# Layer 2 of a graph network: a batch's eight weighed groups summed two per step in four steps instead of one per step in eight

## The chip, the cores and the metric

The kernel runs on one core of one Trainium2 chip. The metric is the device time of one execution in microseconds (us), and lower is better. A core has TensorE (PE, matrix products; its weight loads are told apart as PEld), VectorE (DVE), ScalarE (ACT), GpSimd (POOL, which here mostly issues gathers) and SyncE (SP, which issues plain loads). Each engine works through a list of its own in order, and the lists wait for one another by semaphores.

## The reference, cut to what matters

Four graph layers over 6250 nodes of 128 features and 106,250 edges sorted by destination. The change is in layer 2, a graph attention with 4 heads of 32 features:

```python
h_l = (features @ weight_l).reshape(num_nodes, HEADS, OUT_F)
h_r = (features @ weight_r).reshape(num_nodes, HEADS, OUT_F)
x_i = h_l[tgt]; x_j = h_r[src]
e = jnp.sum(jax.nn.leaky_relu(x_i + x_j, NEG_SLOPE) * att, axis=-1)
seg_max = jax.ops.segment_max(e, tgt, num_segments=num_nodes)
exp_e = jnp.exp(e - seg_max[tgt])
seg_sum = jax.ops.segment_sum(exp_e, tgt, num_segments=num_nodes)
alpha = exp_e / jnp.clip(seg_sum[tgt], 1e-16)
out = jax.ops.segment_sum(x_j * alpha[..., None], tgt, num_segments=num_nodes)
```

## The kernel before, in words

The edges are cut into tiles of 128 and groups of 4 tiles (`GT`), 208 groups in all. When the destinations are sorted, as here, layer 2 runs fused: `steps` unrolls 16 steps (`TURN`) into a loop body, and each engine has its own `fused_step`. Step s brings in group s and, 13 steps later (`LAG`), sums it up:

- POOL issues four indirect gathers, which bring the 4 x 128 source rows of group s into slot s % 16 of a ring (slots 0 to 3 lie in `G`, 4 to 15 in `HT`). Before it writes into a slot it waits until the group that held it, s - 16, is summed (`s_agg`, L880).
- PE adds the destination's rows and the gathered rows in PSUM (L2379, L2382: "the edge sums"), ACT multiplies them by the slope (L1172), DVE takes the larger of both (L1899, "leaky"), and one step later PE takes the product with the attention vector (L2390, "the logits").
- Every 8 steps (`BATCH`) the softmax of a batch of 8 groups is worked out: its gates on DVE at step 9 of a batch's count (L1916 to L1919), PE transposes (L2400) and two scans (L1926, L1927) at 10, the exponential on ACT and more scans with a reciprocal (L1934 to L1942) at 11, a transpose of the shares (L2407) at 12.
- From step 13 the batch's groups are summed. For group a DVE makes a one-hot matrix of its destinations (L1889) in one of two places of `OH`, and multiplies the slot by the shares (L1894). PE multiplies both into one of two PSUM banks, a % 2 (L2415, "the sum"). DVE adds the bank to the accumulator `ACC` one step later (L1906, "the add"). The semaphores are `s_ohg` and `s_wgt` (one-hot and weighed slot ready), `s_agg` (sum done) and `s_aad` (add done, the bank is free).

So before, each step in the steady part has one sum: group s - 13. Order within a step on PE: edge sums of s, logits of s - 1, the batch's transposes, the sum. Order on DVE: one-hot and weighing, leaky of s, the add, then the batch's softmax work. Both orders are the order in which `fused_step` is written.

Of the kernel before, what the change touches and what calls it, by code (L numbers as in the profile page):

```python
# [26 lines left out]
P = 128  # L27
# [39 lines left out]
def build(nc, x, src, dst, edge_attr, g0_w1, g0_b1, g0_w2, g0_b2, g0_eps, g1_w1, g1_b1, g1_w2, g1_b2,  # L67
# [4 lines left out]
    GROUPS = ITERS * RING  # L72
# [39 lines left out]
    TURN = 16  # L112
    LOOPS = GROUPS // TURN
    LAG = 13
    BATCH = 8
# [12 lines left out]
    with ctx:  # L128
# [25 lines left out]
        ACC, DEG = AD[:, 0, :], AD[:, 1, :]  # L154
# [311 lines left out]
        def steps(eng, body, final, starts=lambda i: None, peel=0):  # L466

            here = starts(0)
            for s in range(TURN):
                body(0, s, here)  # L470
            with eng.Fori(1, LOOPS - peel) as i:
                here = starts(i)
                for s in range(TURN):
                    body(i, s, here)
            for i in range(LOOPS - peel, LOOPS + 1):
                here = starts(i)
                for s in range(min(TURN, final - i * TURN)):
                    body(i, s, here)

        def within(i, s, back):  # L480

            return not isinstance(i, int) or 0 <= i * TURN + s - back < GROUPS

        def batch_at(i, s, offset):

            if (s - offset) % BATCH:
                return None
            b = i * 2 + (s - offset) // BATCH
            return b if not isinstance(i, int) or 0 <= b < BATCHES else None

        def group_starts(which, first, n):

            return nc.values_load_multi_w_load_instructions(
                GWIN[0:1, bass.ds(first, n)], engines=[which], min_val=0, max_val=N,
                skip_runtime_bounds_check_because="a window starts at a destination, or at N in the padding")[1]
# [776 lines left out]
        def _(dve):  # L1272
# [352 lines left out]
            def add_bias_block(n, b):  # L1625
                xb = X[:, bass.ds(b, 1), :]
                nc.vector.tensor_tensor(xb, xb, rows[:, n:n + 1, :], ALU.add)
# [146 lines left out]
            for c in range(CHUNKS):  # L1774
                n0 = c * CB * P
                w = min(CB * P, N - n0)
# [104 lines left out]
            per_batch = 9  # L1881

            def fused_step(i, s, starts):
                if within(i, s, LAG):
                    a, par = s - LAG, (s - LAG) % 2
                    if within(i, s, LAG + 2):
                        dve.wait_ge(s_agg, i * TURN + (a - 1))
                    where = LD[:, bass.ds(i * (TURN * GT) + a * GT, GT)].unsqueeze(2).to_broadcast([P, GT, P])
                    nc.vector.tensor_tensor(OH[:, par * GT:(par + 1) * GT, :], iota_b, where, ALU.is_equal).then_inc(s_ohg, 1)  # L1889
                    if a % BATCH == 0:  # L1890
                        dve.wait_ge(s_sharec, i * 2 + (a // BATCH + 1))
                    mine = ring(a % TURN).rearrange("p k (h f) -> p (k h) f", h=HEADS)
                    share = AL[:, a // BATCH % 2, (a % BATCH) * GT:(a % BATCH + 1) * GT, :].rearrange("p k h -> p (k h)").unsqueeze(2).to_broadcast([P, GT * HEADS, HF])
                    nc.vector.tensor_tensor(mine, mine, share, ALU.mult).then_inc(s_wgt, 1)  # L1894
                if within(i, s, 0):
                    par = s % 2
                    dve.wait_ge(s_slope, i * TURN + (s + 1))
                    m = MSG[:, par * GT:(par + 1) * GT, :].rearrange("p k f -> p (k f)")
                    nc.vector.tensor_tensor(m, m, PS[:, 2 + par, :], ALU.max).then_inc(s_lk, 1)  # L1899
                if within(i, s, LAG + 1):  # L1900
                    a = s - LAG - 1
                    dve.wait_ge(s_agg, i * TURN + (a + 1))
                    if within(i, s, LAG + 2):
                        dve.wait_ge(s_aad, i * TURN + a)
                    w = ACC[:, bass.ds(starts[s if not isinstance(i, int) or i > 0 else a], P)]
                    nc.vector.tensor_tensor(w, w, PS[:, a % 2, 0:P], ALU.add).then_inc(s_aad, 1)  # L1906
                if within(i, s, 0) and s % RING == 0:
                    add_bias_block(1, i * (TURN // RING) + s // RING)

                b = batch_at(i, s, LAG - 4)  # L1910
                if b is not None:
                    par = (s - (LAG - 4)) // BATCH % 2
                    slices.at(b, per_batch)
                    loads = i + ((s - (LAG - 4)) // BATCH // 2 + 1)
                    dve.wait_ge(s_line2[par], loads * 16)
                    slices.link(nc.vector.tensor_tensor(FRESH, LINE[par][:, 1:SPAN3 + 2], LINE[par][:, 0:SPAN3 + 1], ALU.not_equal))  # L1916
                    nc.vector.tensor_scalar(SAME, FRESH, -1.0, 1.0, ALU.mult, ALU.add).then_inc(s_gate, 1)
                    dve.wait_ge(s_gate, b + 1)
                    slices.link(nc.vector.tensor_scalar(FRESH, FRESH, -BIG, None, ALU.mult))  # L1919
                b = batch_at(i, s, LAG - 3)  # L1920
                if b is not None:
                    slices.at(b, per_batch)
                    slices.n = slices.n + 2
                    dve.wait_ge(s_slice, b + 1)
                    logits = PS[:, 6, 0:SPAN3]
                    slices.link(nc.vector.tensor_tensor_scan(RUN, FRESH[:, 0:SPAN3], logits, -BIG, ALU.add, ALU.max))  # L1926
                    slices.link(nc.vector.tensor_tensor_scan(TOP[:, ::-1], FRESH[:, 1:SPAN3 + 1][:, ::-1], RUN[:, ::-1], -BIG, ALU.add, ALU.max))  # L1927
                    nc.vector.tensor_tensor(EXPS, logits, TOP, ALU.subtract).then_inc(s_shift, 1)
                b = batch_at(i, s, LAG - 2)
                if b is not None:  # L1930
                    slices.at(b, per_batch)
                    slices.n = slices.n + 4
                    dve.wait_ge(s_exps, b + 1)
                    slices.link(nc.vector.tensor_tensor_scan(RUN, SAME[:, 0:SPAN3], EXPS, 0.0, ALU.mult, ALU.add))  # L1934
                    slices.link(nc.vector.tensor_tensor_scan(TOP[:, P:SPAN3][:, ::-1], FRESH[:, P + 1:SPAN3 + 1][:, ::-1], RUN[:, P:SPAN3][:, ::-1],
                                                             -BIG, ALU.add, ALU.max))
                    here = TOP[:, P:2 * P]
                    slices.link(nc.vector.tensor_scalar(here, here, 1e-16, None, ALU.max))
                    slices.link(nc.vector.reciprocal(here, here))
                    if not isinstance(b, int) or b >= 1:  # L1940
                        dve.wait_ge(s_sharet, b)
                    slices.link(nc.vector.tensor_tensor(SHARES, EXPS[:, P:2 * P], here, ALU.mult))  # L1942
                    dve.sem_inc(s_share, 1)

            def fused():
                nc.vector.memset(LOGITS[:, 0:1, :], 0.0)
                nc.vector.memset(ACC, 0.0).then_inc(s_az, 1)
                dve.wait_ge(s_az, 1)

                def starts(i):  # L1950
                    if not isinstance(i, int):
                        return group_starts(mybir.EngineType.DVE, i * TURN - (LAG + 1), TURN)
                    return group_starts(mybir.EngineType.DVE, max(0, i * TURN - (LAG + 1)), 2 if i == 0 else LAG + 1)
                steps(dve, fused_step, GROUPS + LAG + 1, starts)

            def layer2(grouped):
# [43 lines left out]
        def _(pe):  # L2000
# [369 lines left out]
            def fused_step(i, s, _):  # L2370
                par = s % 2
# [31 lines left out]
                if b is not None:  # L2403
# [1 line left out]
                    if not isinstance(b, int) or b >= 1:  # L2405
                        pe.wait_ge(s_sharec, b)
                    nc.tensor.transpose(PS[:, 7, 0:P], SHARES, ident[:]).then_inc(s_sharet, 1)  # L2407
                if within(i, s, LAG):
                    a = s - LAG
                    pe.wait_ge(s_ohg, i * TURN + (a + 1))  # L2410
                    pe.wait_ge(s_wgt, i * TURN + (a + 1))
                    if within(i, s, LAG + 2):
                        pe.wait_ge(s_aad, i * TURN + (a - 1))
                    for k in range(GT):
                        last = nc.tensor.matmul(PS[:, a % 2, 0:P], ring(a % TURN)[:, k, :], OH[:, (a % 2) * GT + k, :], start=k == 0, stop=k == GT - 1)  # L2415
                    last.then_inc(s_agg, 1)

            def fused():
                steps(pe, fused_step, GROUPS + LAG)
                pe.wait_ge(s_aad, GROUPS)  # L2420
# [53 lines left out]
```

## Time and profile before

| | |
|---|---|
| median of 3 runs | 3337.64 us (3337.43 to 3347.34) |
| the profiled execution | 3330.53 us, of which the span in the trace is 3328.8 us |
| layer 2's fused part | about 1740 to 2869 us of the span |
| busy shares over the whole span | PE 81%, POOL 67%, DVE 52%, ACT 34% |

The profile is one execution. Its page says how busy each engine was and how long an instruction of each line took; the trace behind it can be asked for a timeline of any stretch. Times "from the span's start" are used below as places.

### The profile page before, as it was taken

The numbers are of one execution on the slowest core, as the hardware profiler recorded it, in microseconds if no ns is written. First come the engines' busy times: TensorE is split into PE (matmuls) and PEld (weight loads), VectorE is DVE, ScalarE is ACT, GpSimd is POOL, SyncE is SP. The second block draws the span as 40 slices with busy tenths as digits, with TensorE's granted clock in tenths as the row PEclk, the third lists the DMA queues.
The fourth block names the chain that finished last, engine by engine and source line by source line (L and its number), as shares of the span: only waits on it lengthen the run. The fifth ranks groups of instructions, "written<-read, shape, count | busy, mean of one in ns | idle before, by whom it ended". The sixth has DMA issues, their size and how long they took to land.

```text
span 3328.8 us, 64929 instructions
## 1 busy us (share of the span) xinstructions
PE 2704.9 (81%) x18251; PEld 2281.1 (69%) x18252; DVE 1714.4 (52%) x3646; ACT 1140.9 (34%) x2717; POOL 2230.9 (67%) x2209
## 2 busy tenths in 40 slices
PE   6878788888788759999777787887778787589996
PEld 2667666776667648988566666766666666579885
DVE  6666666666666654333414555555555555632113
ACT  3433333333333351000444444344444443320003
POOL 3777777777777717777027777777777777077771
PEclk8988998889998979999879989799998989689998
DMA  5455455555455536777045444344444444177772
GB/s 140 132 148 154 149 148 148 155 149 148 148 154 149 147 90 189 214 211 208 12 117 133 116 114 117 107 116 116 114 117 115 117 116 109 42 200 213 208 205 75
DMA packets 429185, 462.59 MB, mean 139 GB/s; under 512 B 52956, under 2 KB 357302, under 8 KB 429110
## 3 DMA queue, kind: packets, MB, share of 16 engines
q1 hardware_dynamic: 347334, 262.74, 27.8%
q0 software_dynamic: 69888, 143.27, 17.4%
q10 hardware_dynamic: 11888, 55.64, 4.4%
q8 instruction: 39, 0.64, 0.1%
q14 instruction: 36, 0.29, 0.0%
HBM read 385.80 MB, written 75.65 MB: 139 GB/s over the span
## 4 chain that ended last, share of the span: by engine, by line
POOL 18%; PE 13%; issue 12%; DMA 5%; DVE 2%; ACT 2%; DVEq 0%; POOLq 0%; ACTq 0%; SPq 0%
POOL HT L887 12%; POOL G L887 3%; POOL G L843 2%; DMA G<-table,IDX 2%; PE PS L2210 2%; PE PS L2211 2%; PE PS L2212 2%; DMA HT<-table,IDX 2%; PE PS L2415 1%; PE PS L2197 1%; PE PS L2379 1%; PE PS L2382 1%; PE PS L2390 1%; PE PS L2269 1%; ACT H L946 1%
## 5 line engine op out<-in xcount | busy, mean ns | idle before, releaser
L822 POOL DMA_INDIRECT G<-table,IDX x832 | 847.5, 1019 | 286.6 <-issue 255.6
L887 POOL DMA_INDIRECT HT<-table,IDX x624 | 635.7, 1019 | 214.7 <-issue 200.0
L843 POOL DMA_INDIRECT G<-table,IDX x520 | 520.7, 1001 | 315.0 <-issue 297.7
L2135 PE MATMUL PS<-EL 128*128 128x196 bf16 x2176 | 431.1, 361 | 113.7 <-DVE EL L1652 113.2
L2210 PE MATMUL PS<-HT,EL 128*128 128x256 bf16 x1666 | 454.9, 273 | 0.2
L2211 PE MATMUL PS<-HT,H 128*128 128x256 bf16 x1666 | 454.9, 273 | 0.0
L2212 PE MATMUL PS<-HT,H 128*128 128x256 bf16 x1666 | 454.8, 273 | 0.0
L2103 PE MATMUL PS<-OH,MSG 128*128 128x128 f32 x1664 | 373.5, 310 | 99.2 <-issue 51.4
L2135 PEld LDWEIGHTS PS<-EL 128*128 x2176 | 299.9, 145 | 202.7 <-issue 170.2
L1040 ACT CAST HT<-PS 128x392 bf16<-128x392 f32 x544 | 264.5, 486 | 456.4 <-PE PS L2135 450.2
L2379 PE MATMUL PS<-OH,EA 128*128 128x512 f32 x416 | 268.2, 732 | 187.4 <-DMA HT<-table,IDX 133.9
L2103 PEld LDWEIGHTS PS<-OH,MSG 128*128 128x128 f32 x1664 | 295.8, 220 | 136.4 <-issue 121.7
L2105 PE MATMUL PS<-OH,ones 128*128 128x128 f32 x1664 | 362.8, 304 | 0.0
L1899 DVE TENSOR_TENSOR MSG<-MSG,PS 128x512 f32<-128x512 f32 x208 | 142.7, 686 | 424.3 <-ACT MSG L1172 423.6
L887 POOL DMA_INDIRECT G<-table,IDX x208 | 209.3, 1006 | 183.8 <-issue 180.2
L1636 DVE TENSOR_TENSOR MSG<-G,EA 128x512 f32<-128x512 f32 x208 | 144.0, 692 | 344.0 <-issue 204.6
L2105 PEld LDWEIGHTS PS<-OH,ones 128*128 128x128 f32 x1664 | 293.2, 220 | 0.0
L1710 DVE TENSOR_TENSOR AD<-AD,PS 128x128 f32 x130 | 37.5, 289 | 475.7 <-PE PS L2197 475.7
L1652 DVE TENSOR_TENSOR EL<-iota_key,HT 128x784 bf16<-128x784 bf16 x544 | 276.5, 559 | 0.0
L2382 PEld LDWEIGHTS PS<-ident,HT 128*128 128x128 f32 x1248 | 192.5, 221 | 92.6 <-issue 92.6
L1172 ACT ACTIVATE MSG<-PS 128x512 f32<-128x512 f32 x208 | 124.2, 597 | 367.8 <-PE PS L2382 367.8
L1074 ACT CAST IDX<-SRC 128x4 int32 (+1 forms) x130 | 24.2, 193 | 577.0 <-DMA G<-table,IDX 577.0
(232 smaller groups left out, 4639.7 us busy)
## 6 DMA issues: line engine op xcount, KB each, us to landing
HT<-counts SPq DMA_DIRECT2D x238, 448.0 KB
counts<-HT ACTq DMA_DIRECT2D x68, 784.0 KB, 3.8
EA<-dst_line SPq DMA_DIRECT2D x208, 256.0 KB
EA<-in_edge_attr_dram SPq DMA_DIRECT2D x207, 256.0 KB
G<-table,IDX POOLq DMA_INDIRECT x1560
EA<-hl_table SPq DMA_DIRECT2D x208, 64.0 KB
table<-H SPq DMA_DIRECT2D x39, 256.0 KB, 2.3
HT<-table,IDX POOLq DMA_INDIRECT x624
```

The costliest lines, as they stand in the source:

```text
L822: nc.gpsimd.indirect_dma_start(G[:, slot, :], None, (table[0], table[2])[n], bass.IndirectOffsetOnAxis(IDX[:, slot:slot + 1], 0)).then_inc ...
L843: nc.gpsimd.indirect_dma_start(G[:, slot, :], None, which, bass.IndirectOffsetOnAxis(IDX[:, slot:slot + 1], 0)).then_inc(s_gathb[q], 16)
L887: nc.gpsimd.indirect_dma_start(ring(s)[:, k, :], None, table[2], bass.IndirectOffsetOnAxis(IDX[:, at:at + 1], 0)).then_inc(s_gath[s % RING ...
L1040: nc.scalar.copy(STAGE[:, cc % 2, :, pair * 2 * DW:(pair + 1) * 2 * DW].rearrange("p b (w d) -> p b w d", w=2), PS[:, 4 + pair % 4, 0:2 * ...
L1652: nc.vector.tensor_tensor(KEY[:, pair % 4], iota_key[:], here, ALU.is_equal).then_inc(s_key, 1)
L2103: last = nc.tensor.matmul(PS[:, 2 * b, to], buf[:, at + k, :], OH[:, q * GT + k, :], start=first, stop=final)
L2105: last = nc.tensor.matmul(PS[:, 2 * b + 1, to], ones[:], OH[:, q * GT + k, :], start=first, stop=final)
L2135: last = nc.tensor.matmul(to, rows_here, KEY[:, pair % 4, :, 2 * w + k], start=k == 0, stop=k == 1)
L2210: nc.tensor.matmul(to, HI[:, b, :], here, start=b == 0, stop=False)
L2211: nc.tensor.matmul(to, HB[:, b, 0, :], here, start=False, stop=False)
L2212: last = nc.tensor.matmul(to, HB[:, b, 1, :], here, start=False, stop=b == NB - 1)
L2379: nc.tensor.matmul(PS[:, 2 + par, :], EA[:, q, :], OHT[:, par * GT:(par + 1) * GT, :].rearrange("p k f -> p (k f)"), start=True, stop=False)
```

## The change

A new helper `pair_at` gives the groups that belong to a step: in the first four steps of a batch's turn two groups each (0 and 1, 2 and 3, 4 and 5, 6 and 7), in the other four none. It replaces the condition "group s - LAG" in three places: DVE's one-hots and weighing, DVE's adds (still one step later) and PE's sums. A batch's sums so stand in steps 13 to 16 of its count and no sum in 17 to 20. The two places for one-hots and the two PSUM banks stay, and with them the waits: a one-hot of group a waits for the sum of a - 2, and the sum of a for the add of a - 2. The addresses at which the adds write are read into registers for the groups from i * 16 - 12 on instead of i * 16 - 14.

```diff
+        def pair_at(i, s, offset):
+
+            turn = (s - offset) % BATCH
+            if turn >= BATCH // 2:
+                return []
+            a = s - offset - turn + 2 * turn
+            return [a + k for k in range(2) if not isinstance(i, int) or 0 <= i * TURN + a + k < GROUPS]
...
             def fused_step(i, s, starts):
-                if within(i, s, LAG):
-                    a, par = s - LAG, (s - LAG) % 2
-                    if within(i, s, LAG + 2):
+                for a in pair_at(i, s, LAG):
+                    par = a % 2
+                    if within(i, a, 2):
                         dve.wait_ge(s_agg, i * TURN + (a - 1))
...
-                if within(i, s, LAG + 1):
-                    a = s - LAG - 1
+                for a in pair_at(i, s, LAG + 1):
                     dve.wait_ge(s_agg, i * TURN + (a + 1))
-                    if within(i, s, LAG + 2):
+                    if within(i, a, 1):
                         dve.wait_ge(s_aad, i * TURN + a)
-                    w = ACC[:, bass.ds(starts[s if not isinstance(i, int) or i > 0 else a], P)]
+                    w = ACC[:, bass.ds(starts[a + (12 if not isinstance(i, int) or i > 0 else 0)], P)]
                     nc.vector.tensor_tensor(w, w, PS[:, a % 2, 0:P], ALU.add).then_inc(s_aad, 1)
...
-                        return group_starts(mybir.EngineType.DVE, i * TURN - (LAG + 1), TURN)
-                    return group_starts(mybir.EngineType.DVE, max(0, i * TURN - (LAG + 1)), 2 if i == 0 else LAG + 1)
+                        return group_starts(mybir.EngineType.DVE, i * TURN - 12, TURN)
+                    return group_starts(mybir.EngineType.DVE, max(0, i * TURN - 12), 4 if i == 0 else 12)
...
-                if within(i, s, LAG):
-                    a = s - LAG
+                for a in pair_at(i, s, LAG):
                     pe.wait_ge(s_ohg, i * TURN + (a + 1))
                     pe.wait_ge(s_wgt, i * TURN + (a + 1))
-                    if within(i, s, LAG + 2):
+                    if within(i, a, 2):
                         pe.wait_ge(s_aad, i * TURN + (a - 1))
```

PE's list before, at the end of the loop body: the second step of a batch's summing (group 1 of a batch). The wait named chain_ends_transposed_or_group_sums_added is `s_aad`; rows_weighed is `s_wgt`, sum_onehots_ready is `s_ohg`, leaky_ready is `s_lk`.

```order
L2379 MATMUL PS<-OH,EA 128x512 [waits gathered_2,leaky_ready,windows_loaded_2,transposed_onehots_copied]
L2382 MATMUL PS<-ident,HT 128x128 x4
L2388 REGISTER_ALU [waits leaky_ready]
L2390 MATMUL PS<-att,MSG 128x4 [waits logits_copied]
L2390 MATMUL PS<-att,MSG 128x4 x3
L2415 MATMUL PS<-OH,G 128x128 [waits chain_ends_transposed_or_group_sums_added,scan_input_copied_or_rows_weighed,onehots_transposed_or_sum_onehots_ready]
L2415 MATMUL PS<-OH,G 128x128 x3
```

The same step of PE now (L2386, L2389, L2397 and L2421 are L2379, L2382, L2390 and L2415 of before). In it stand the sums of groups 2 and 3.

```order
L2386 MATMUL PS<-OH,EA 128x512 [waits gathered_2,leaky_ready,windows_loaded_2,transposed_onehots_copied]
L2389 MATMUL PS<-ident,HT 128x128 x4
L2395 REGISTER_ALU [waits leaky_ready]
L2397 MATMUL PS<-att,MSG 128x4 [waits logits_copied]
L2397 MATMUL PS<-att,MSG 128x4 x3
L2421 MATMUL PS<-OH,G 128x128 [waits chain_ends_transposed_or_group_sums_added,scan_input_copied_or_rows_weighed,onehots_transposed_or_sum_onehots_ready]
L2421 MATMUL PS<-OH,G 128x128 x3
L2421 MATMUL PS<-OH,G 128x128 [waits chain_ends_transposed_or_group_sums_added,scan_input_copied_or_rows_weighed,onehots_transposed_or_sum_onehots_ready]
L2421 MATMUL PS<-OH,G 128x128 x3
```

The add for which the first of these sums waits, that of group 0, is now the one that DVE does in the same step; before, the sum in this step (group 1) waited for no add of its own batch. DVE's list now for the same step (L1897, L1902, L1907, L1913 are L1889, L1894, L1899, L1906 of before):

```order
L1897 TENSOR_TENSOR OH<-iota_row,LD 128x512
L1902 TENSOR_TENSOR G<-G,H 128x512
L1897 ISA [waits chain_ends_ready_or_group_sums_done]
L1897 TENSOR_TENSOR OH<-iota_row,LD 128x512
L1902 TENSOR_TENSOR G<-G,H 128x512
L1905 REGISTER_ALU
L1907 TENSOR_TENSOR MSG<-MSG,PS 128x512 [waits sloped_sums_beside_rows]
L1913 ISA [waits chain_ends_transposed_or_group_sums_added,chain_ends_ready_or_group_sums_done]
L1913 TENSOR_TENSOR AD<-AD,PS 128x128
L1913 ISA [waits chain_ends_transposed_or_group_sums_added,chain_ends_ready_or_group_sums_done]
L1913 TENSOR_TENSOR AD<-AD,PS 128x128
```

Both adds stand behind the leaky of the step, which waits for ACT and so for the edge sums of the step. In the four steps without sums DVE has the leaky and the batch's softmax work alone.

## Rows read from the trace of the kernel before

**Rows 1.** The page's costliest groups, POOL's gathers: line, engine, operation, count | busy, mean ns | idle before.

```profile
L887 POOL DMA_INDIRECT HT<-table,IDX x624 | 635.7, 1019 | 214.7 <-issue 200.0
...
L887 POOL DMA_INDIRECT G<-table,IDX x208 | 209.3, 1006 | 183.8 <-issue 180.2
```

**Rows 2.** Windows: stretch, its us, busy of PE, PEld, DVE, ACT, POOL, granted clock, DMA.

```profile
2400.00:2600.00 200.00, 161.36 (x996) 132.77 (x996) 110.29 (x207) 84.09 (x201) 153.24 (x151) 0.90 0.44 115
```

**Rows 3.** Line L887: durations min/median/max in ns, first and last start; idle before, times.

```profile
L887 POOL DMA_INDIRECT HT<-table,IDX x624: 939/945/1612, 1740.8 to 2826.9; - x156
L887 POOL DMA_INDIRECT G<-table,IDX x208: 940/945/1461, 1702.8 to 2763.4; - x104
...
  issue: 380.2, 789
  PE PS L2415: 14.0, 29
```

**Rows 4.** Timeline of one step, all engines: start, us, instruction, [idle before and releaser].

```profile
2009.72 0.94 POOL L887 DMA_INDIRECT HT<-table,IDX  x1 [0.30 <-issue]
...
2012.90 1.10 PE L2379 MATMUL PS<-OH,EA 128*128 128x512 f32 x2 [1.54 <-DMA HT<-table,IDX]
...
2013.83 1.05 PE L2382 MATMUL PS<-ident,HT 128*128 128x128 f32 x8
...
2014.72 0.95 PE L2390 MATMUL PS<-att,MSG 128*128 128x4 f32 x8
2014.92 0.60 ACT L1172 ACTIVATE MSG<-PS 128x512 f32<-128x512 f32 x1 [1.26 <-PE PS L2382]
...
2015.54 1.14 PE L2415 MATMUL PS<-OH,HT 128*128 128x128 f32 x8
2015.55 0.69 DVE L1899 TENSOR_TENSOR MSG<-MSG,PS 128x512 f32<-128x512 f32 x1 [3.23 <-ACT MSG L1172]
...
2016.16 0.28 DVE L1906 TENSOR_TENSOR AD<-AD,PS 128x128 f32 x1
2016.36 0.68 DVE L1889 TENSOR_TENSOR OH<-iota_row,LD 128x512 f32<-128x512 f32 x1
2016.96 0.68 DVE L1894 TENSOR_TENSOR HT<-HT,H 128x512 f32<-128x512 f32 x1
2017.22 1.24 POOL L887 DMA_INDIRECT HT<-table,IDX  x1 [0.30 <-issue]
...
2017.92 1.10 PE L2379 MATMUL PS<-OH,EA 128*128 128x512 f32 x2 [1.25 <-DMA HT<-table,IDX]
```

**Rows 5.** Timeline, a leaky, the gather that starts in it, the next one-hot.

```profile
2025.92 0.69 DVE L1899 TENSOR_TENSOR MSG<-MSG,PS 128x512 f32<-128x512 f32 x1 [3.26 <-ACT MSG L1172]
2026.28 0.94 POOL L887 DMA_INDIRECT HT<-table,IDX  x1 [0.30 <-issue]
...
2026.93 0.68 DVE L1889 TENSOR_TENSOR OH<-iota_row,LD 128x512 f32<-128x512 f32 x1
```

**Rows 6.** Timeline of PE, the step of the last group (207).

```profile
2831.10 2.04 PE L2379 MATMUL PS<-OH,EA 128*128 128x512 f32 x2 [2.66 <-DMA HT<-table,IDX]
...
2832.94 1.91 PE L2382 MATMUL PS<-ident,HT 128*128 128x128 f32 x8
...
2834.65 1.71 PE L2390 MATMUL PS<-att,MSG 128*128 128x4 f32 x8
...
2836.21 2.05 PE L2415 MATMUL PS<-OH,G 128*128 128x128 f32 x8
```

**Rows 7.** Timeline of POOL, the longest wait for a slot.

```profile
1913.95 1.40 POOL L887 DMA_INDIRECT HT<-table,IDX  x1 [2.00 <-PE PS L2415]
```

**Rows 8.** Timeline of DVE at layer 2's end: a one-hot, the last two adds.

```profile
2854.32 0.68 DVE L1889 TENSOR_TENSOR OH<-iota_row,LD 128x512 f32<-128x512 f32 x1
...
2867.39 0.28 DVE L1906 TENSOR_TENSOR AD<-AD,PS 128x128 f32 x1
...
2868.84 0.29 DVE L1906 TENSOR_TENSOR AD<-AD,PS 128x128 f32 x1 [1.17 <-PE PS L2415]
```

## The prediction

> **What bounds the kernel now.** I read the page's costliest groups first, then the windows, then POOL's line, then the timeline of single steps. The page puts PE at 81% and POOL at 67%, which says little about layer 2, the only place that is changed. There the reader is to look at POOL's gathers. 204 of the 208 groups are gathered from 1740.8 us on, the last gather starting at 2826.9 [rows 3]: 1086 us for 815 intervals, 1.333 us each, 5.33 us for a group. A gather takes 0.945 us in the median [rows 3] and 0.30 us of issue stand between two [rows 4]: 1.245 us. So 815 x 1.245 = 1015 of the 1086 us are POOL's own pace, and nothing in the change touches that. PE is busy in 161 of 200 us [rows 2], but in the step of the timeline it waits 1.54 us for the gathered rows, and 1.25 us in the next [rows 4]. PE follows POOL; it does not lead it.
>
> What is left is 1086 - 1015 = 71 us above POOL's pace. Two things make it up. (a) Longer gathers: the means are 1019 and 1006 ns against 945 [rows 1, 3], so 624 x 0.074 + 208 x 0.061 = 59 us. The step shows why: the weighing L1894 runs to 2017.64, a gather starts in it at 2017.22 and takes 1.24 us [rows 4]. 0.42 us of the DVE instruction were left, and the gather is 0.30 us longer. (b) Real stalls for a free slot: 14.0 us in 29 waits, less 0.30 us of issue in each, is 5 us [rows 3]; the 12 us that remain of the 71 once the 59 are taken off are the upper bound, since some waits stand under "issue". The longest was 2.00 us [rows 7].
>
> **The change, part by part.** No instruction is added or removed: 208 one-hots, weighings, sums and adds stay. What moves is where they stand.
>
> *The steps with two sums.* Times from the start of the edge sums, by [rows 4]: the edge sums end at 1.98 (2014.88), slope and leaky follow, the add ends at 3.54 (2016.44). Before, the sum ran beside all this (from 2.64). Now, in three of the four steps, the first sum waits for an add that stands behind the leaky: it can start at about 3.65, and two sums end at about 3.65 + 1.14 + 1.05 = 5.8. The first of the four steps waits for no add of its batch: 2.64 + 2.2 = 4.9. Against 5.33 from POOL, PE falls behind by 3 x 0.5 = 1.5 us in a batch. The four steps without a sum need 2.8 (the logits' end, 2015.67), so the first of them takes that back. For a batch that is 4.9 + 3 x 5.8 + 4 x 2.8 = 33.5 us of PE, against 42.6 us of POOL. So this added wait is hidden by the wait for gathers. Queued behind a waiting sum are only the next edge sums, for which ACT and then DVE wait; ACT's copy of the indices for POOL is made four groups ahead, over 10 us, so it has room.
>
> *The slots.* Group a + 16 may be gathered once a is summed. The gathers of the group three on start 2 x 5.33 + 1.25 = 11.9 us behind the last gather of the present one, which itself started 3.18 us before the edge sums (2009.72 to 2012.90) [rows 4]: so a slot must be free 8.7 us into the step. The sum ended at 3.8 before; only a lag of 4.9 us made POOL stall. Now the first slot of a batch is as tight as before and the other seven are free one to four steps earlier; and the softmax's scans, which held DVE up in the steps where PE had sums as well, fall into steps without. I take 8 us of (b) as gone; bounds 0 and 12.
>
> *The longer gathers.* As many DVE instructions of the harmful kind are there as before: 416 one-hots and weighings of 0.68 us. The leaky is not of that kind: a gather started inside it, at 2026.28, and took 0.94 [rows 5]. What counts is how many gathers start inside a one-hot or weighing. One by one they filled 1.28 us of a step of 5.33, and about one gather a step started there; in pairs they make a run of about 2.6 us, in which two start, every second step. To first order nothing changes. The present phase is not quite neutral: over starts at random, 416 x 0.68 / 1.333 = 212 would be hit for an average of 0.56 x 0.56 / (2 x 0.68) = 0.23 us (what is left, less the 0.12 us that the row shows to be free), 49 us, beside the scans' share; the whole of (a) with the scans is 59. I take 3 us more. Bounds: every gather of a run hit late, or two in a run hit for next to nothing; that is +30 and -25 us.
>
> Here the Trainium skill speaks (SBUF — State Buffer, section "Who interferes with whom"): of a VectorE instruction with two inputs in SBUF and a GpSimd instruction that reads SBUF, the one that starts second is blocked until the other has ended. By [rows 4] the gather is indeed held by the weighing. But by [rows 5] the one-hot at 2026.93 started inside the gather that ran to 2027.22 and took its usual 0.68 us. By the page's rule each run of four would be stretched by up to 0.9 us for each gather in it, two gathers in a run would make a two-sum step 1.8 us longer and a batch's PE time 33.5 + 4 x 1.8 = 41 us, so near 42.6 that rival A below would come true with little help; by the row nothing is stretched. I follow the row and add no chance for it.
>
> *The end of layer 2.* After the last gather nothing hides PE and DVE. Before, one add followed another every 1.45 us (2867.39 to 2868.84), and from a one-hot near the start of the last batch's sums (2854.32) to the last add's end at 2869.13 passed 14.8 us [rows 8]. Now the first pair needs four DVE instructions (2.6 us) and a sum (1.2), and each of three further pairs: one-hot and weighing 1.3, add 0.3, two sums 2.2, about 0.2 of signals, so 4.0 us; with 0.5 for the last adds 16.3 us. That is 1.5 to 2 us more; I take +2, bounds -3 and +6 (sums at 2.05 us, as in [rows 6]). The start of layer 2 has no sums, and the other layers are the same.
>
> Sum: -8 + 3 + 2 = -3 us, against the profiled execution 3330.5: 3327.5. That execution lay 7 us under the median of the runs shown; on the median it is 3337.6 - 3 = 3335 us.
>
> **The rivals.**
> *A. PE becomes the bound through its clock* (the slower side). A step at the lower level (1.2 GHz): the last group's edge sums took 3.75 us, the logits 1.71, a sum 2.05 [rows 6]. A two-sum step comes to 9.4 us, one without to 5.5: a batch wholly at 1.2 GHz needs 59.6 us, at 2.4 GHz 33.5. It meets POOL's 42.6 at a third of the steps; now it is a fifth, by the granted clock 0.90 = 1 - 0.2 / 2 [rows 2]. For it: the low step of [rows 6] came behind 2.66 us of idle PE, while the steps behind 1.54 and 1.25 ran fast [rows 4], and the steps without sums now leave 5.33 - 2.8 = 2.5 us idle, three times in a batch. Against: a step without sums at 1.2 GHz needs 5.5 us and so leaves no gap, and the two-sum steps leave only the 0.65 us before their first sum. At 36% it would be 42.9 plus slots freed late, say 0.7 us a batch: 26 x 0.7 = +18, 3356 us.
> The Trainium skill has the same in general form (TensorE: Matmul & The Clock Gate, section "What's actually happening"): the array's clock is halved after idling and given back once it is busy. By that rule any of the three gaps could start the next step at 1.2 GHz, and the sum would be that of A; the rows show such a fall behind 2.66 us and none behind 1.54.
> *B. The gathers get faster* (faster). In steps without sums no gather is hit by a one-hot. If the two in a run are hit in their first tenths, a third of (a) goes with all of (b): -20 - 12 + 2 = -30; half of that, 3320 us, is what I price. For it: POOL's starts and DVE's runs are tied by the landing of each group, so a phase could hold for the whole layer. Against: phase drifts as each delay moves the next start.
> *C. The same tie the other way*: both gathers of a run are hit for 0.3 us and more: 26 x 0.7 = +18 over my value, less the stalls: +15, 3352 us.
> That the change does not do what it says is out: both lists show the pairs.
>
> **How the numbers follow.** Forecast (-3, no change that can be told) 0.56; B 0.24; A 0.12; C 0.08. A measurement of this kernel can tell 0.3%, 10 us, from no change. B as priced lies beyond that bound: faster 0.24. So do A and C: slower 0.20. The forecast's own range lies within it: no change 0.56. The forecast's own range is 3328 to 3345 (the bounds of the slots, the gathers and the end seldom add up); taking in the nearer part of B and of A and C, 3318 to 3352.
>
> **What would show it.** In the profile after: POOL's waits for the sum near 29 x 0.30 or fewer waits at all, and none of 2 us; mean gather between 0.99 and 1.04 us; first sums of steps 14 to 16 released by the add, about 0.65 us of idle each; PE idle of 2 to 2.5 us in steps without sums, and a granted clock between 0.85 and 0.90; last gather at 2819 to 2830, last add some 43 us behind it (42 before). A granted clock under 0.84 with POOL waiting for sums would mean A; a mean gather of 0.98 us or of 1.05 us B or C. A layer 2 more than 10 us off 1129 with POOL's gathers unchanged would mean that the whole argument, POOL as the bound, is wrong.

## The result and the profile after

The changed kernel takes 3315.17 us (median of 8 runs, 3313.92 to 3321.96) against 3337.53 us before (8 runs, 3326.16 to 3347.34). The ratio is 0.9937, interval 0.9918 to 0.9955: faster by 15 to 27 us. Forecast were 3335 us and no change; the range began at 3318. The profiled executions differ by less, 3321.96 against 3330.53 us.

POOL's gathers first, on the page and on their line: busy, mean ns | idle before; then min/median/max ns, first and last start; then what POOL waited for. They answer to [rows 1, 3].

```profile
L895 POOL DMA_INDIRECT HT<-table,IDX x624 | 630.2, 1010 | 208.6 <-issue 196.7
...
L895 POOL DMA_INDIRECT G<-table,IDX x208 | 209.2, 1006 | 181.9 <-issue 178.2
```

```profile
L895 POOL DMA_INDIRECT HT<-table,IDX x624: 940/945/1663, 1743.8 to 2817.0; - x156
...
  issue: 374.9, 781
  PE PS L2421: 9.4, 31
```

The gathers take 1073.2 us from first to last start (1086.1 before). The 31 waits for a sum are 0.30 us each, the plain issue: no stall for a slot is left, where 5 us and one of 2.00 us were [rows 3, 7]. The mean gather into `HT` went from 1019 to 1010 ns (into `G` 1006 in both), where the forecast had it slightly longer.

What PE waited for in layer 2: line, releaser, us in total, times, longest. The kernel before, then the changed one.

```profile
PE PS L2379 <- DMA HT<-table,IDX: 133.9, 97, 2.7
PE PS L2379 <- DMA G<-table,IDX: 46.6, 32, 2.5
PE PS L2415 <- DVE OH L1889: 27.1, 29, 1.8
```

```profile
PE PS L2386 <- DMA HT<-table,IDX: 76.3, 56, 2.9
PE PS L2421 <- DVE AD L1913: 73.5, 78, 2.0
PE PS L2386 <- DMA G<-table,IDX: 23.6, 13, 2.9
...
PE PS L2421 <- DVE OH L1897: 1.1, 1, 1.1
```

The new wait is there: 78 waits for an add, 0.94 us each (0.65 had been worked out), and the waits for one-hots are gone, 25 of whose 29 stood beside the softmax work of the next batch. The clock did not fall (the window that answers to [rows 2]: granted clock 0.91 against 0.90):

```profile
2400.00:2600.00 200.00, 160.46 (x1013) 134.58 (x1014) 119.80 (x220) 85.47 (x210) 153.51 (x153) 0.91 0.45 118
```

The end of layer 2 answers to [rows 6, 8]: a one-hot of the last batch, a pair's sums at half clock, the last add. From the last gather's start (2817.0) to 2859.34 are 42.3 us, 42.2 before.

```profile
2839.80 0.69 DVE L1897 TENSOR_TENSOR OH<-iota_row,LD 128x512 f32<-128x512 f32 x1 [0.15 <-DVE H L1949]
...
2841.37 3.75 PE L2421 MATMUL PS<-OH,HT 128*128 128x128 f32 x16 [1.13 <-DVE OH L1897]
...
2859.05 0.29 DVE L1913 TENSOR_TENSOR AD<-AD,PS 128x128 f32 x1 [1.27 <-PE PS L2421]
```

### The profile page after: what moved, and what is told of

Same layout as the page of the kernel before. It is cut to its first block, busy times and chain, and to the rows that moved or that the text cites. A ratio compares the mean times of both kernels' runs of the same rounds, so it can differ in the third digit from the quotient of the medians.

```text
span 3320.2 us, 64845 instructions
## 1 busy us (share of the span) xinstructions
PE 2713.5 (82%) x18251; PEld 2297.9 (69%) x18252; DVE 1732.8 (52%) x3646; ACT 1138.3 (34%) x2717; POOL 2225.9 (67%) x2209
## 4 chain that ended last, share of the span: by engine, by line
PE 17%; POOL 14%; issue 10%; DMA 6%; DVE 3%; ACT 2%; DVEq 0%; POOLq 0%; ACTq 0%; SPq 0%
POOL HT L895 9%; DMA HT<-table,IDX 3%; POOL G L895 3%; PE PS L2421 3%; POOL G L851 2%; PE PS L2386 2%; PE PS L2389 2%; PE PS L2217 2%; PE PS L2219 2%; PE PS L2218 2%; DMA G<-table,IDX 2%; PE PS L2204 1%; PE PS L2397 1%; PE PS L2276 1%; ACT H L954 1%
## 5 line engine op out<-in xcount | busy, mean ns | idle before, releaser
L895 POOL DMA_INDIRECT HT<-table,IDX x624 | 630.2, 1010 | 208.6 <-issue 196.7
L851 POOL DMA_INDIRECT G<-table,IDX x520 | 523.2, 1006 | 314.5 <-issue 297.4
L2386 PE MATMUL PS<-OH,EA 128*128 128x512 f32 x416 | 267.2, 729 | 122.6 <-DMA HT<-table,IDX 76.3
L895 POOL DMA_INDIRECT G<-table,IDX x208 | 209.2, 1006 | 181.9 <-issue 178.2
L1907 DVE TENSOR_TENSOR MSG<-MSG,PS 128x512 f32<-128x512 f32 x208 | 142.9, 687 | 329.5 <-ACT MSG L1180 323.0
L2389 PEld LDWEIGHTS PS<-ident,HT 128*128 128x128 f32 x1248 | 199.4, 228 | 94.9 <-issue 94.9
L2397 PEld LDWEIGHTS PS<-att,MSG 128*128 128x128 f32 x1664 | 225.2, 210 | 1.0 <-DVE MSG L1907 1.0
```

Of the source, the lines that this page charges most:

```text
L851: nc.gpsimd.indirect_dma_start(G[:, slot, :], None, which, bass.IndirectOffsetOnAxis(IDX[:, slot:slot + 1], 0)).then_inc(s_gathb[q], 16)
L895: nc.gpsimd.indirect_dma_start(ring(s)[:, k, :], None, table[2], bass.IndirectOffsetOnAxis(IDX[:, at:at + 1], 0)).then_inc(s_gath[s % RING ...
L2386: nc.tensor.matmul(PS[:, 2 + par, :], EA[:, q, :], OHT[:, par * GT:(par + 1) * GT, :].rearrange("p k f -> p (k f)"), start=True, stop=False)
L2389: last = nc.tensor.matmul(PS[:, 2 + par, k * P:(k + 1) * P], ring(s)[:, k, :], ident[:], start=False, stop=k == GT - 1)
```

## The experiments

One quantity in them needs a word. For each of the 816 gathers behind the first 16 I took from the timeline what it took beyond 0.945 us (its *hold*) and whether a one-hot or weighing was running when it started; one-hots and weighings that follow one another within 0.1 us are a *run*. Before, a run has two instructions, in the changed kernel four as a rule. "Slots" is what stood between gathers beyond 0.30 us each.

| kernel | gathers, us | all holds | holds by runs | slots |
|---|---|---|---|---|
| before, four profiles | 1086, 1088, 1078, 1089 | 58, 54, 53, 58 | 41, 40, 38, 43 | 14, 19, 10, 16 |
| changed, three profiles | 1073, 1071, 1066 | 52, 52, 46 | 33, 34, 33 | 7, 5, 6 |
| adds first (e3) | 1047 | 29 | 19 | 4 |
| every second step (e4) | 1059 | 37 | 24 | 7 |
| before, no one-hots (e5) | 1040 | 16 | - | 9 |
| changed, no one-hots (e6) | 1040 | 18 | - | 8 |
| pairs split (e7) | 1072 | 52 | 32 | 5 |
| before, add first (e8) | 1080 | 52 | 42 | 13 |
| short weighing (e9) | 1072 | 51 | 39 | 7 |

(About 4 us under "slots" are rounding and the loop's turn, in every kernel. The holds and slots are good to 1 or 2 us: the plain gather itself is 0.944 to 0.947 us from run to run. From e3 on each row is one profile.)

**e1 and e2: both kernels again.**

> The kernel before, once more, for a second profiled execution and for its spread. Theory S (slots): the profiled execution of before was a lucky one; others lose more on POOL's waits for a free slot. Then this profile, if slower than 3330 us, shows waits of POOL for PE's sums well over 14 us in all and a last gather later than 2827, with the mean gather the same (1.01 to 1.02 us). Theory H (hits): the mean gather is longer (1.03 us and more) and the waits stay at 14 us. Theory E (elsewhere): layer 2 keeps its 1128 us and the difference lies outside it. Ratio 1.00 +- 0.003.

> The changed kernel once more. All theories: ratio 0.993 to 0.995. Theory S: POOL's waits for sums stay at 0.30 us of issue each and layer 2 takes 1105 to 1116 us whatever the total is. Theory E: layer 2 takes 1116 us again and what is faster lies outside it.

Ratios 1.0001 (0.9981 to 1.0020) and 0.9938 (0.9915 to 0.9961). Layer 2, from the first gather into HT to the last add: 1129.0 and 1113.4 us, against 1128.4 and 1115.6 in the first profiles. What lies behind layer 2 takes 460 to 461 us in all four; its start moves by 6 us in the kernel before and by 3 in the changed one. So what the change does it does in layer 2, by 14 us there. E came true on one point, though: e1's profiled execution is 8 us longer than the first, and that lies ahead of layer 2 and behind it, not in it. S's sign in e1 came as well, POOL's waits for sums being 20.8 us in 32, but layer 2 is no longer for it, since the holds are 4 to 5 us fewer.

```profile
  PE PS L2415: 20.8, 32
```

**e3: the adds ahead of the leaky.** Is the new wait of PE hidden?

```diff
+                for a in pair_at(i, s, LAG + 1):
+                    dve.wait_ge(s_agg, i * TURN + (a + 1))
...
+                    nc.vector.tensor_tensor(w, w, PS[:, a % 2, 0:P], ALU.add).then_inc(s_aad, 1)
                 if within(i, s, 0):
...
                     nc.vector.tensor_tensor(m, m, PS[:, 2 + par, :], ALU.max).then_inc(s_lk, 1)
-                for a in pair_at(i, s, LAG + 1):
-                    dve.wait_ge(s_agg, i * TURN + (a + 1))
...
```

> The changed kernel with DVE's two adds ahead of the leaky instead of behind it, so that the second to fourth pair of sums no longer waits for an add of its own step (about 0.9 us of idle PE each, 5.47 us a step). If POOL alone bounds layer 2 this wait is hidden: ratio to before the same as the changed kernel's (0.993 to 0.995). If PE's lag behind POOL costs anything in the changed kernel: 10 us and more faster than it, ratio 0.990 or less.

3297.38 us against 3338.6, ratio 0.9879 (0.9853 to 0.9904): 22 us better than the changed kernel beside it (e2, 3319.43), and the fastest of the kernels that leave nothing out. The wait was not hidden. But it is not PE's time that was won. PE's waits for adds:

```profile
PE PS L2421 <- DVE AD L1908: 6.2, 4, 1.7
```

and the gathers themselves got shorter, 986 and 960 ns in the mean:

```profile
L895 POOL DMA_INDIRECT HT<-table,IDX x624 | 615.0, 986 | 209.9 <-issue 196.8
...
L895 POOL DMA_INDIRECT G<-table,IDX x208 | 199.6, 960 | 181.3 <-issue 173.7
```

Holds fell from 52 to 29 us, which is nearly all that the gathers won. So theory H came to the front: what counts is how long the runs hold gathers.

**e4: a pair in every second step.**

```diff
-            turn = (s - offset) % BATCH
-            if turn >= BATCH // 2:
+            if (s - offset) % 2:
                 return []
-            a = s - offset - turn + 2 * turn
+            a = s - offset
```

> Pairs of sums, but in every second step (groups 0 and 1 in step 13, 2 and 3 in 15, 4 and 5 in 17, 6 and 7 in 19), so two of the four pairs still stand beside the softmax work of the next batch, and slots come free at most one step earlier than before. Pairing without the clearing of the softmax's steps. Theory S, that the gain comes from slots freed earlier and PE free in the softmax's steps: little of the gain, ratio 0.997 to 1.003, POOL waits for sums of 5 us net and more. Theory H, that pairs of DVE runs meet fewer gathers: the gain of the change in full, 0.993, with a mean gather at or under 1.01 us.

3311.81 us, ratio 0.9917 (0.9893 to 0.9941): the gain in full, mean hold lower than in the changed kernel. H's number; S alone, with sums still beside the softmax work, expected no gain. PE does wait for one-hots there:

```profile
PE PS L2420 <- DVE OH L1896: 19.4, 12, 3.9
```

Seven of these waits, 9.2 us, stand beside the softmax work (25 and 22.9 us in the kernel before), the rest behind the last gather. Yet POOL's 32 waits for a sum are 9.8 us in all, 0.31 each: the slot stalls are gone all the same. What e4 doesn't separate: here, as in e3, no sum waits for an add of its own step. Its end of layer 2 took 48.5 us from the last gather, 6 longer.

**e5 and e6: neither one-hots nor weighings.**

```diff
-                    nc.vector.tensor_tensor(OH[:, par * GT:(par + 1) * GT, :], iota_b, where, ALU.is_equal).then_inc(s_ohg, 1)
+                    dve.sem_inc(s_ohg, 1)
...
-                    nc.vector.tensor_tensor(mine, mine, share, ALU.mult).then_inc(s_wgt, 1)
+                    dve.sem_inc(s_wgt, 1)
```

> The kernel before without DVE's one-hots and weighings in layer 2 (their semaphores are raised at once; the sums take whatever stands in OH and the unweighed rows). What is left of gathers held by DVE is the softmax's scans and gates, about 16 us. Theory H (the runs of one-hots and weighings hold gathers: 41 us before, 33 in the changed kernel): the last gather 41 us and more earlier than before, and less than 3 us apart from the next kernel in the time of the gathers. Theory S (slots): slot waits of several us stay here and are gone in the next.

> The changed kernel without the one-hots and weighings, as the kernel before it in this list. Theory H: what the change gives without them is only the slot waits: within 3 us of its partner if S is small, 8 to 12 us less if S holds. The one-hots' share of the change is what is missing of 14 us.

(Both kernels leave out the two instructions in each of the 208 groups, so what they sum is not the result.) 3278.28 and 3277.96 us, ratios 0.9838 (0.9812 to 0.9863) and 0.9842 (0.9815 to 0.9870); the gathers take 1040.0 and 1040.1 us. Without the runs the change gives nothing at all. And its wait costs the gathers nothing: two-sum steps still go at 5.47 us in e6, where POOL passes them at 1.245 us a gather. So both of the change's gains, fewer holds and no slot stalls, hang on the one-hots and weighings. That they hold gathers is measured; that they made PE late with the sums, and slots with it, is argued, since e5 takes their work from DVE and their holds from POOL at once. The means, e5 then e6:

```profile
L887 POOL DMA_INDIRECT HT<-table,IDX x624 | 606.4, 972 | 211.7 <-issue 184.6
```

```profile
L895 POOL DMA_INDIRECT HT<-table,IDX x624 | 608.3, 975 | 208.6 <-issue 197.0
```

H's numbers came (gathers 41 us and more shorter, under 3 us between the two kernels); the 8 to 12 us that would have been left for S did not: net of issue POOL's waits for sums are 2 us in e5 and none in e6.

**e7: the pair's DVE work cut in two.**

```diff
-                for a in pair_at(i, s, LAG):
...
+                now, old = pair_at(i, s, LAG), pair_at(i, s, LAG + 1)
+                for a in now[:1]:
+                    take(a)
+                for a in old[:1]:
+                    put(a)
                 if within(i, s, 0):
...
+                for a in now[1:]:
+                    take(a)
+                for a in old[1:]:
+                    put(a)
```

(`take` is the one-hot and the weighing of one group, `put` the add of one.)

> The changed kernel with each pair's DVE work cut in two: one-hot and weighing of the first group, add, leaky, then one-hot and weighing of the second, add. Same steps, same slots, same sums as the changed kernel, but DVE runs of two instructions instead of four. Theory H (a run costs one delay whatever its length): 200 and more runs at 0.2 to 0.3 us, 41 to 60 us of longer gathers in them against 33 in the changed kernel and 19 with the adds first; layer 2 8 to 27 us longer than the changed kernel, ratio to before 0.997 to 1.003. Rival P (the place of the adds alone made the gain of the adds-first kernel): ratio at or under the changed kernel's 0.994.

3312.59 us, ratio 0.9944 (0.9924 to 0.9964), the changed kernel's. H's expectation failed. The timeline tells why in part. There were 188 runs, near the 200, but in 43 places two of them stood behind one another with only an add between (0.12 us). In 37 of these a gather started in each, and the two holds were 0.10 and 0.14 us, together about one. All holds by runs came to 32 us, 0.17 us for a run. The number of runs alone does not set the holds; what each run costs counts as much.

**e8: the kernel before with the add first.**

```diff
+                if within(i, s, LAG + 1):
...
+                    nc.vector.tensor_tensor(w, w, PS[:, a % 2, 0:P], ALU.add).then_inc(s_aad, 1)
                 if within(i, s, 0):
...
                     nc.vector.tensor_tensor(m, m, PS[:, 2 + par, :], ALU.max).then_inc(s_lk, 1)
-                if within(i, s, LAG + 1):
...
```

> The kernel before, one sum per step, with only the add moved ahead of the leaky. Theory H: runs stay runs of two, nothing to gain, ratio 0.998 to 1.002. Rival P (the place of the adds): ratio 0.990 to 0.995.

3325.85 against 3330.25 us, ratio 0.9990 (0.9971 to 1.0009). The place of the add gives nothing without pairs; rival P falls.

**e9: a shorter weighing.** In every profile with runs of four from gapless pairs, two gathers start in a run, and the second is never held: 91 of them at 0.001 us in the changed kernel, the first 92 at 0.321. Why? The last of the experiments on this starts from the adds-first kernel (e3) and leaves out the weighing of every fourth tile; against e3 its edit is:

```diff
-                    nc.vector.tensor_tensor(mine, mine, share, ALU.mult).then_inc(s_wgt, 1)
+                    part = 3 * HEADS
+                    nc.vector.tensor_tensor(mine[:, 0:part], mine[:, 0:part], share[:, 0:part], ALU.mult).then_inc(s_wgt, 1)
```

> The adds-first kernel with the weighing cut to three of a group's four tiles (the fourth stays unweighed), so that a one-hot and a weighing together take about 1.08 us instead of 1.21 us. Six profiles show that the second gather that starts in a run of four is never held (0.00 us), the first one 0.18 to 0.32 us. Theory R (resonance: the second start comes 1.245 us after the first was let go, and two DVE instructions take 1.21 us, so it falls on a boundary between two of them again): here the second start falls 0.17 us off the boundary, and the mean hold of second starts rises to 0.1 us and more. Rival F (GpSimd, once held, is not held again by the same run): second starts stay at 0.00.

Resonance it is (theory R; F falls). With less work for DVE the one execution took 3318.44 us, beside 3326.22 and 3334.60 for the kernel before in the same session, so that most of e3's gain over it is gone, and its gathers 1072 us against 1047 in e3. Of 151 starts in runs of four, 96 were first ones (0.23 us), 55 second ones, held 0.29 us each: 16 us that were not there. One run of it, the lines of DVE and POOL, both gathers held:

```profile
2052.37 0.68 DVE L1897 TENSOR_TENSOR OH<-iota_row,LD 128x512 f32<-128x512 f32 x1
2052.58 1.29 POOL L895 DMA_INDIRECT HT<-table,IDX  x1 [0.30 <-issue]
2052.97 0.55 DVE L1903 TENSOR_TENSOR G<-G,H 128x384 f32<-128x384 f32 x1
2053.44 0.68 DVE L1897 TENSOR_TENSOR OH<-iota_row,LD 128x512 f32<-128x512 f32 x1
2054.04 0.55 DVE L1903 TENSOR_TENSOR G<-G,H 128x384 f32<-128x384 f32 x1
2054.17 1.23 POOL L895 DMA_INDIRECT HT<-table,IDX  x1 [0.30 <-issue]
```

And two runs of the changed kernel, in two successive two-sum steps:

```profile
2228.41 0.69 DVE L1897 TENSOR_TENSOR OH<-iota_row,LD 128x512 f32<-128x512 f32 x1 [0.93 <-PE PS L2421]
...
2229.02 0.68 DVE L1902 TENSOR_TENSOR HT<-HT,H 128x512 f32<-128x512 f32 x1
2229.12 1.41 POOL L895 DMA_INDIRECT G<-table,IDX  x1 [0.30 <-issue]
2229.62 0.69 DVE L1897 TENSOR_TENSOR OH<-iota_row,LD 128x512 f32<-128x512 f32 x1
...
2230.23 0.68 DVE L1902 TENSOR_TENSOR HT<-HT,H 128x512 f32<-128x512 f32 x1
...
2230.83 0.95 POOL L895 DMA_INDIRECT G<-table,IDX  x1 [0.30 <-issue]
...
2234.51 0.69 DVE L1897 TENSOR_TENSOR OH<-iota_row,LD 128x512 f32<-128x512 f32 x1 [1.56 <-PE PS L2421]
2234.59 1.44 POOL L895 DMA_INDIRECT G<-table,IDX  x1 [0.30 <-issue]
```

The gather at 2229.12 is held by the weighing until 0.12 us before its end; 1.245 us on, two DVE instructions later, the one at 2230.83 starts 0.08 us before the end of the next weighing and goes free. Four gathers on, at 2234.59, the next run holds again, and 5.47 us lie between the two held ones. That is the length of a two-sum step with its wait for the add (the edge sums start at 2228.99 and 2234.46), not POOL's own 4.98 us. In this step the run has pulled POOL to PE's pace, half a microsecond slower. It is the commonest case, not the only one: in 49 of the 63 places where two runs of four stand in neighbouring steps both hold a gather, and in 28 of these the held gathers end 5.5 us apart; with the adds first (e3) that distance doesn't occur. The steps' holds, worked out by place in the batch, are 0.24 to 0.37 us in all four two-sum steps (mean of three profiles), and 0.07, 0.32, 0.04 and 0.06 with the adds first.

**e10 to e12: three more profiles.**

> A third profile of the kernel before: gathers over 1080 to 1100 us, one-hot and weighing runs hold gathers for 38 to 43 us, slot waits net of issue 4 to 20 us. If the gap between the medians (20 us) lies wholly in layer 2, the mean of the profiles of layer 2 lies 20 us over that of the changed kernel; so far it is 14.

> A fourth profile of the kernel before, taken only to widen the sample: the same ranges as for the third, layer 2 between 1122 and 1145 us.

> A third profile of the changed kernel: layer 2 at 1110 to 1118 us, holds by runs of one-hots and weighings 32 to 35 us, slot waits net of issue under 2 us.

One execution each: 3326.22, 3334.60 and 3315.56 us. Layer 2 took 1119.3, 1130.8 and 1107.7 us; the last is below what was expected, and so are the gathers of the first, 1078 us. Holds by runs and slot waits lie in the expected ranges. Over all profiles the mean is 1126.9 us before (four) and 1112.2 us after (three): 14.7 us. The medians differ by 22 and 19 us, with intervals that begin at 15 and 13; whether the few us between are chance of the profiled executions stays open.

## Why the prediction was wrong

- *POOL bounds layer 2, at 1.245 us a gather*: right. Take the holds and slot stalls away and the time follows (e5, e6).
- *Slots, -8 us*: right in size, -9 us in the means of the table (14.9 to 5.8). Of the two reasons given, the second (no sums beside the softmax work) fits PE's waits for one-hots, 27.1 to 1.1 us, but can't be all: in e4 part of these waits stays and every stall is gone. What e4 and the changed kernel share is the first reason, slots freed earlier, and fewer holds; how the 9 us divide between them stays open.
- *The longer gathers, +3 us*: this is the step that failed, "To first order nothing changes". A term of +3 us, with the holds of starts at random as its price, measured -6 us in the means (55.6 to 49.7; by one-hots and weighings alone 40.4 to 33.3, given back in part by the scans). I had seen that two gathers start in a run of four, and counted two holds. The second is free, since two DVE instructions (2229.02 to 2230.23: 1.21 us) nearly match POOL's 1.245 us; e9, which breaks the match, brings it back. So 194 starts in runs, 0.21 us each, became 103 that pay, 0.32 us each (and 92 that don't). Rival B had this direction, with a third of the holds as its full effect; a tenth is what came. As priced (half of -30 us, which on the median of before gives 3322.6 us and not the 3320 written) it came nearest in time. But its condition, both gathers of a run hit in their first tenths, is not what happened: one is hit in full and one not at all.
- *The added wait is hidden by the wait for gathers*: by itself yes (e6), with the runs no: 5.47 us steps pass to POOL through the holds. e3, without the wait, is faster than the changed kernel by 22 us. That PE waits for gathers on average did not settle it; its pace in the two-sum steps did reach POOL. The coupling rests on the places counted above and on one profile of e3.
- *The end, +2 us*: +0.4 (means 41.7 and 42.1), and that by luck. From the first one-hot of the last batch to the last add it is 19.5 us now (2839.80 to 2859.34) and was 16.2 (from 2852.92), 3.3 more, with pairs 4.0 us and more apart as worked out. But that one-hot comes 22.8 us behind the last gather's start instead of 26.0: the sums of the batch before no longer stand beside the last batch's softmax (their last one-hot is 10.9 us behind the last gather's start, 21.2 before), which the forecast left out.
- *The clock (rival A)*: did not come; 0.897 to 0.902 against 0.897 to 0.905 of before. (A slip in its sum: by [rows 6] the step's edge sums and logits take 5.3 us, 2831.10 to 2836.36, not 5.5; nothing hangs on it.)

The sum: -9 - 6 + 0.4 = -15 us in layer 2, where -3 had been forecast; 9 of the 12 us between are the gathers' term. The medians moved by 22 us; for the 7 us beyond layer 2's 15 the runs show no place. Of the rule in the Trainium skill (SBUF — State Buffer, "Who interferes with whom") the runs bear out the half on the gathers alone: they were held, while the one-hots and weighings that started inside a gather kept their 0.68 us (296 of them in the changed kernel, 0.69 in the mean, none over 0.73).

## What to carry to other kernels

When the bound engine is lengthened by another's short instructions, their number and their busy time don't give the price; ask where the bound engine's starts fall in them. Two periods that nearly match (here 1.21 and 1.245 us) made a long run cost one hold. A wait that an average calls hidden can still come through such a coupling, so it is worth taking out: try the order first (here the adds ahead of the leaky, 3297 us). Cutting work can break the match: the short weighing made the gathers 25 us longer in the one execution taken.

## What the runs showed of the hardware

- A gather that starts while DVE runs a `tensor_tensor` with both inputs in SBUF is longer by what is left of that instruction less about 0.12 us (kernel before, the 131 starts in one-hots and weighings with over 0.15 us left: 0.116 to 0.132 us less); with an input in PSUM it is not (120 starts inside the leaky L1907 of the changed kernel: 0.00 us). In the same profile scans on SBUF hold as well (24 starts inside L1934: 0.36 us each), scans with an input in PSUM do not (19 inside L1933: 0.00 us), nor does the reciprocal (25 starts: 0.00 us).
- So a gather that starts in the last 0.1 us of such an instruction goes free (2230.83 above). Two DVE instructions in a row overlap by 0.08 us, and it goes free there even where the next one has just begun. In the changed kernel:

```profile
2236.33 0.72 DVE L1902 TENSOR_TENSOR HT<-HT,H 128x512 f32<-128x512 f32 x1
2236.33 0.94 POOL L895 DMA_INDIRECT G<-table,IDX  x1 [0.30 <-issue]
```

  Over all the profiles together all 243 gathers that started up to 0.02 us behind the next one-hot or weighing were free, and all 89 that started 0.05 to 0.08 us behind it were held by it, for 0.36 to 0.51 us.
